# A one-layer language tower on one core: the last masks all on VectorE, the first q norms and h copies later on ScalarE, identity turns in the first pauses

### What does this kernel compute?

```python
h = take(weight.T, x) + bias
n = layernorm(h)
q, k, v = heads(n @ Wq), heads(n @ Wk), heads(n @ Wv)
scores = einsum('bhlt', l2norm(q), l2norm(k)) * sigmoid(n @ Wb + bb) * tril
h = h + (scores @ v) @ Wo
y = layernorm(h)
gate = softmax(y @ router_W.T + router_b); top 2 of 6, renormalised
h = h + (y @ base_W.T + base_b) + shared_B(shared_A(y)) + sum(gate * routed_B(routed_A(y)))
```

### What was edited?

On ScalarE, the first sequence's q norms and h copies leave the end of the step in which it is a and go into the next, in which it is b: the norms behind the second of the four k tiles, the h copies behind the fourth. The second kT copy goes ahead of the second squared q in that step too. On TensorE, identity turns are put in the steps without a b. In the drain all masks are done by VectorE, without the copies on ScalarE and the masks on GpSimd, and the orders of ScalarE, VectorE and TensorE are changed. The diff's core:

```diff
@@ GpSimd, drain
                     scale_v(a, 2)
-                    mask_copied(a, 0)
-                    mask_copied(a, 1)
                     scale_v(a, 3)
-                    mask_copied(a, 2)
-                    mask_copied(a, 3)
@@ ScalarE, run
                 def run(n, a, b, c):
+                    first_two = a and (not b or is_first(b))
                     if a:
                         square_high(a, 0)
-                        if not b:
+                        if first_two:
                             take_kT(a, 1)
                         square_high(a, 1)
-                        if b:
+                        if not first_two:
                             take_kT(a, 1)
                     if c:
                         take_y(c, 0)
                     if a:
                         take_k(a, 0)
                         take_k(a, 1)
+                    if b and is_first(b):
+                        norm_q(b, 0)
+                        norm_q(b, 1)
                     if n and is_first(n):
                         lead_norm(n)
                     if n and not b:
@@
                     if a:
                         take_k(a, 2)
                         take_k(a, 3)
+                    if b and is_first(b):
+                        keep_h(b)
@@
                         take_kT(n, 0)
-                    if a and not b:
-                        norm_q(a, 0)
-                        norm_q(a, 1)
-                        keep_h(a)
                     if b:
                         norm_2(b)
@@ ScalarE, drain
-                    copy_scores(a, 0)
-                    copy_scores(a, 1)
                     pair_rstd(b, 1)
                     pair_norm(b, 1)
                     pair_take_y(b, 1)
                     exp_logits(c, 1)
-                    copy_scores(a, 2)
                     pair_take_aw(c, 1)
-                    copy_scores(a, 3)
+                    exp_logits(b, 0)
                     pair_rstd(a, 0)
-                    exp_logits(b, 0)
                     pair_norm(a, 0)
                     pair_take_aw(b, 0)
+                    exp_logits(b, 1)
                     pair_take_y(a, 0)
-                    exp_logits(b, 1)
                     pair_rstd(a, 1)
+                    pair_norm(a, 1)
+                    pair_take_aw(b, 1)
                     exp_logits(a, 0)
-                    pair_take_aw(b, 1)
-                    pair_norm(a, 1)
-                    pair_take_aw(a, 0)
                     pair_take_y(a, 1)
                     exp_logits(a, 1)
+                    pair_take_aw(a, 0)
                     pair_take_aw(a, 1)
@@ VectorE, mask
-                    for g in range(GROUPS - 1 if is_last(b) else GROUPS):
+                    for g in range(GROUPS):
@@ VectorE, drain
                     mask(a, 0)
-                    state_out(a)
                     residual2(c, 0)
                     residual2(c, 1)
                     pair_var(b, 1)
+                    state_out(a)
                     mask(a, 1)
...
                     mask(a, 2)
-                    residual1(a, 1)
                     residual2(c, 2)
                     residual2(c, 3)
+                    residual1(a, 1)
+                    mask(a, 3)
+                    attn_out(a, 2)
                     pair_var(a, 0)
-                    mask(a, 3)
+                    gate_a(b, 0)
+                    residual1(a, 2)
+                    gate_rank(b, 0)
+                    gate_b(b, 0)
                     pair_shift(a, 0)
...
@@ TensorE, run
                     if c:
                         c_y(c, 0)
+                    if a and not b:
+                        keep_busy(cps, 5)
                     if a:
                         a_k(a, 0)
                         a_k(a, 1)
+                    if a and not b:
+                        keep_busy(cps, 4)
...
+                    if a and not b:
+                        keep_busy(cps, 4)
                     if a:
                         a_norm(a, 0)
                         a_norm(a, 1)
+                    if a and not b:
+                        keep_busy(cps, 4)
...
+                    if n and not b:
+                        keep_busy(cps, 6)
                     if n:
                         a_qk(n, "q", wq, 0)
@@ TensorE, drain
                     pair_ff(b, 0)
+                    b_heads(a, 2)
                     pair_ff(b, 1)
-                    b_heads(a, 2)
+                    b_project(a, 2)
                     pair_ff(b, 2)
-                    b_project(a, 2)
+                    b_heads(a, 3)
                     pair_ff(b, 3)
                     pair_turn(b, 0)
-                    b_heads(a, 3)
+                    b_project(a, 3)
                     pair_y(a, 0)
-                    b_project(a, 3)
-                    pe.wait_ge(score_copied, T)
-                    keep_busy(ffn[:, 3], 3)
+                    pair_low(b, 0)
+                    pe.wait_ge(masked, a.at(T * GROUPS, T * GROUPS))
+                    keep_busy(ffn[:, 3], 6)
                     pair_ff(a, 0)
                     pair_ff(a, 1)
-                    pair_low(b, 0)
                     pair_turn(b, 1)
                     pe.wait_ge(h2_ready, a.at(T, T))
-                    keep_busy(attn, 6)
-                    pair_low(b, 1)
-                    keep_busy(attn, 5)
-                    pair_turn(a, 0)
                     keep_busy(attn, 5)
                     pair_y(a, 1)
-                    pair_low(a, 0)
+                    pair_low(b, 1)
                     keep_busy(attn, 6)
                     pair_ff(a, 2)
                     pair_ff(a, 3)
-                    keep_busy(attn, 24)
+                    pair_turn(a, 0)
+                    keep_busy(attn, 9)
+                    pair_low(a, 0)
+                    keep_busy(attn, 5)
                     pair_turn(a, 1)
                     keep_busy(attn, 5)
                     pair_low(a, 1)
```

More of the change, by code:

```diff
@@ L303, in build @@
         pair_gating = sem("pair_gating")
-        score_copied = sem("score_copied")
-        masked_copied = sem("masked_copied")
         cps_out = sem("cps_out")
@@ L361, in h2_of @@
             return rows[0] if is_last(c) else h2[c.parity]
-        score_copy = [ksq[:, pair_tiles(i), :].rearrange("p t (m l) -> p (t m) l", l=P) for i in range(2)]
         def gates_of(c, p):
@@ L515, in run @@
                         scale_v(a)
[L517 to L522, removed]
                 def drain(a, b, c):
@@ L644, in pair_norm @@
                             .then_inc(pair_yn_ready, 1)
[L646 to L654, removed]
                 def turned_out(n, k):
@@ L806, in drain @@
                     take_v(a, 3)
+                    norm_k(a)
                     exp_beta(a)
-                    norm_k(a)
                     pair_norm(b, 0)
@@ L1201, in drain @@
                     mask(a, 2)
-                    residual1(a, 1)
                     residual2(c, 2)
                     residual2(c, 3)
+                    residual1(a, 1)
+                    mask(a, 3)
+                    attn_out(a, 2)
                     pair_var(a, 0)
-                    mask(a, 3)
+                    gate_a(b, 0)
+                    residual1(a, 2)
+                    gate_rank(b, 0)
+                    gate_b(b, 0)
                     pair_shift(a, 0)
[L1208 to L1211, removed]
                     gate_c(b, 0)
-                    residual1(a, 2)
+                    attn_out(a, 3)
                     gate_a(b, 1)
                     gate_rank(b, 1)
-                    attn_out(a, 3)
+                    residual1(a, 3)
                     pair_y_low(a, 0)
+                    pair_var(a, 1)
                     gate_b(b, 1)
-                    residual1(a, 3)
+                    pair_shift(a, 1)
                     gate_c(b, 1)
-                    pair_var(a, 1)
+                    residual2(b, 0)
+                    residual2(b, 1)
                     gate_a(a, 0)
                     gate_rank(a, 0)
-                    pair_shift(a, 1)
+                    pair_y_low(a, 1)
+                    residual2(b, 2)
+                    residual2(b, 3)
                     gate_b(a, 0)
                     gate_c(a, 0)
[L1227 to L1233, removed]
                     gate_a(a, 1)
@@ L1237, in drain @@
                     gate_c(a, 1)
+                    residual2(a, 0)
+                    residual2(a, 1)
                     residual2(a, 2)
@@ L1346, in b_scores @@
                             wait_for(pe, out_ready, b.at(T, -T))
[L1347 to L1351, removed]
+                    wait_for(pe, masked, b.at(T * GROUPS, GROUPS * t))
                     for m in range(KH):
@@ L1379, in b_heads @@
                     pe.wait_ge(vz_ready, b.at(T, t + 1))
[L1380 to L1384, removed]
+                    pe.wait_ge(masked, b.at(T * GROUPS, GROUPS * (t + 1)))
```

(19 more changed lines are left out.)

### Where does the old version spend its time?

One profiled execution on the slowest core, in us unless ns is written; L12 is line 12 of the kernel. 1 busy time (PEld: TensorE's weight loads), 2 busy tenths in 40 slices (PEclk: granted clock), 3 DMA queues, 4 the chain that ended last, 5 costly groups with the idle time before them and its releaser, 6 DMA issues.

```text
span 595.8 us, 16748 instructions
## 1 busy us (share of the span) xinstructions
PE 565.9 (95%) x5977; PEld 458.9 (77%) x5977; DVE 494.1 (83%) x1255; ACT 318.8 (54%) x767; POOL 260.7 (44%) x342
## 2 busy tenths in 40 slices
PE   4779999999999999999999999999999999999897
PEld 4557678787887878788787878878787887878686
DVE  4557698897979889797988979798897979889985
ACT  3673745646565564656556465655646565563321
POOL 5836454617154462715446171544627154231200
PEclk9999999999999999999999999999999999999999
DMA  4101000102020010202001020200102020010002
GB/s 139 66 10 30 28 10 13 62 1 72 2 71 1 9 61 0 70 0 70 1 11 59 0 70 0 70 1 10 60 0 70 0 70 0 0 37 1 21 19 72
DMA packets 14527, 19.18 MB, mean 32 GB/s; under 512 B 2353, under 2 KB 12450, under 8 KB 14498
## 3 DMA queue, kind: packets, MB, share of 16 engines
q1 hardware_dynamic: 11426, 10.40, 5.3%
q0 software_dynamic: 3072, 8.39, 4.9%
HBM read 10.39 MB, written 8.39 MB: 32 GB/s over the span
## 4 chain that ended last, share of the span: by engine, by line
PE 83%; DVE 10%; issue 3%; ACT 1%; POOL 1%; DMA 1%; DVEq 0%; POOLq 0%
PE fronts L1304 12%; PE score L1355 11%; PE attn L1402 10%; PE attn L1415 9%; PE score L1446 9%; PE fronts L1317 8%; DVE probs L855 6%; PE attn L1396 5%; PE score L1453 4%; PE fronts L1289 2%; PE attn L1369 2%; PE fronts L1494 1%; PE fronts L1337 1%; PE fronts L1329 1%; PE cps L1250 1%
## 5 line engine op out<-in xcount | busy, mean ns | idle before, releaser
L855 DVE TENSOR_TENSOR probs<-score,causal 128x512 f32<-128x512 f32 x252 | 156.5, 683 | 28.4 <-PE score L1355 26.7
L492 POOL TENSOR_TENSOR vz<-vraw,vscale 128x256 f32<-128x256 f32 x64 | 44.5, 725 | 102.6 <-DVE vscale L1014 102.6
L434 POOL DMA_INDIRECT rows<-table_in,idx x64 | 62.6, 978 | 27.8 <-issue 14.3
L1355 PE MATMUL score<-qeo,kT 32*128 32x256 f32 x1024 | 74.3, 404 | 0.1
L472 POOL TENSOR_SCALAR xn<-rows,rstd,nmr 128x256 f32<-128x256 f32 x30 | 16.4, 554 | 127.3 <-DVE nmr L1039 127.3
L1402 PE MATMUL attn<-probs,vz 128*32 128x128 f32 x2048 | 69.8, 277 | 2.3 <-DVE state L873 2.1
L1415 PE MATMUL attn<-wo,attnT 128*128 128x256 f32 x256 | 69.2, 393 | 0.8 <-DVE attnT L866 0.8
L1402 PEld LDWEIGHTS attn<-probs,vz 128*32 128x32 f32 x2048 | 52.9, 110 | 14.0 <-issue 14.0
L1415 PEld LDWEIGHTS attn<-wo,attnT 128*128 128x128 f32 x256 | 44.5, 189 | 16.2 <-issue 10.7
L1355 PEld LDWEIGHTS score<-qeo,kT 32*128 32x128 f32 x1024 | 46.7, 186 | 13.0 <-issue 9.9
L462 POOL TENSOR_TENSOR qsq_low<-rq,qsq_high 128x512 fp32r<-128x512 f32 x32 | 40.5, 1286 | 28.0 <-ACT qsq_high L588 28.0
(11 more groups left out here) (159 smaller groups left out, 1346.2 us busy)
## 6 DMA issues: line engine op xcount, KB each, us to landing
result<-h SPq DMA_DIRECT2D x13, 512.0 KB, 2.9
rows<-table_in,idx POOLq DMA_INDIRECT x64, 2.9
result<-h SPq DMA_DIRECT2D x4, 256.0 KB, 2.2
wff_raw<-w_ff_in SPq DMA_DIRECT2D x1, 374.0 KB
vraw<-w_vb_in SPq DMA_DIRECT2D x1, 272.0 KB, 4.2
ksq<-w_q_in SPq DMA_DIRECT2D x1, 256.0 KB, 3.7
ksq<-w_k_in SPq DMA_DIRECT2D x1, 256.0 KB, 4.0
wo<-w_o_in SPq DMA_DIRECT2D x1, 256.0 KB
```

Source lines behind the costliest of these rows:

```text
L434: nc.gpsimd.indirect_dma_start(out=rows[n.parity][:, t, :], out_offset=None, in_=table, in_offset=bass.IndirectOffsetOnAxis(ap=idx[n.parit ...
L492: nc.gpsimd.tensor_tensor(v_heads(vz[a.parity], t, 0, PAIRS), v3, s3, ALU.mult) \
L855: nc.vector.tensor_tensor(probs[t % 2][:, g].rearrange("p m e l -> p (m e) l"), score[:, g].rearrange("p m e l -> p (m e) l"), causal[:].u ...
L1355: mm = nc.tensor.matmul(score[:, g, m].rearrange("p e l -> p (e l)"), kT[b.parity][rows_, m, t * P:t * P + P], qeo[b.parity][rows_, m, t]. ...
```

### How fast was the old version?

| | us |
|---|---|
| median of 3 runs | 599.89 (597.45 to 600.12) |
| the profiled execution | 597.62 |
| its span | 595.8 |
| PE busy | 565.9 (95%) |
| DVE busy | 494.1 (83%) |
| ACT busy | 318.8 (54%) |
| POOL busy | 260.7 (44%) |

### What did the forecast say?

At the head the kernel is bound by a chain through GpSimd, not by TensorE. A head loss of 7.7 us less 3 us from the drain makes it 4.7 us slower: 604.6 us, 8 in 10 between 600.5 and 608.0.

### Faster or slower?

Slower: a run takes 1.1% more time than it did.

With the change the kernel takes 605.04 us (median of 4 runs, 603.58 to 607.25) against 598.67 us (median of 4 runs, 597.43 to 600.12): 1.0112 times as long, 95% interval 1.0082 to 1.0141. The profiled execution took 603.58 us, with a span of 601.3 us against 595.8: 5.5 us more. The runs of the kernel before fall into two groups: of 14 timed beside the experiments, nine took 597.44 to 598.73 us at a mean granted clock of 0.996 to 0.999, and five 599.84 to 600.15 at 0.991.

A forecast was written before the change was run, and what follows sets the result against it.

The forecast's parts named there:

- The head: Where the change acts: later h copies delay gather, subtractions and q norm product by 6.2 us, plus 1.5; loss 7.7 us.
- TensorE's earlier start on the k turns: At the head: this gain is lost in the wait for the q norm product; no size of its own.
- The clock behind the pause: Behind TensorE's pause of some 8 us at the head: score products run slower, adding 1.5 us.
- That the loss stays: Behind the head: TensorE is busy nearly throughout, so the loss of 7.7 us is not won back.
- The drain: Ahead of the last feed-forward products: eight identity turns, one turn, one low-rank product go; with shorter gate order, maybe 3 us.
- a shorter order of the gates: In the drain: counted with the products that go toward a gain of 3 us; no size of its own.
- The sum: Whole kernel: net 4.7 us slower, predicted time 604.6 us.
- The way to the other side: Head wait mostly refilled at full clock, losing 3 us; drain gives 6; 597 us; faster by over 0.5% given 0.07.

### Why was the prediction right, and where its sizes were off?

**The main cause.** The change puts the first sequence's four h copies on ScalarE behind work that doesn't need to precede them, and the third sequence's gather on GpSimd waits for them, because it overwrites the rows that they copy. In GpSimd's order the two subtractions for the second sequence's q norm product stand behind that gather. The copies end 6.3 us later (47.52 us for 41.23), so the subtractions do (56.01 for 49.78), and TensorE, with nothing else in its order, waits 7.62 us. This was shown from both ends: with the copies alone put back, and the q norms left late, the kernel took 594.75 us for 605.04; with the subtractions put ahead of the gather, and copies and norms left late, 597.71 us.

**The head, predicted at 7.7 us: 6.2 for later copies and 1.5 for the clock.** Measured 7.5: 6.1 for the wait and 1.4 for the clock. The end of the copies was put at about 47.5 us (47.52), the end of the subtractions 8.55 us behind them (8.49) and TensorE's pause at some 8 us (7.62). The prediction also said that TensorE's earlier start on the k turns (transposes of k) would be lost in the wait, and it was: they start 1.7 us earlier and nothing of it is left behind the wait. So the forecast was right here by its mechanism and by its size.

**The clock behind the pause, predicted at 1.5 us.** Measured 1.4: with 66 identity turns (products of the identity with itself that nothing needs) in the wait, it ended at the same time, the clock stayed up, and the next step began 1.38 us earlier. The kernel before had a clock fall of about this size in the same step (a group of score products took 2.09 us there for 1.15), but it lay ahead of the subtractions' end, for which TensorE still waited 0.47 us; so nothing was to be set off against the 1.5. The Trainium skill, "TensorE: Matmul & The Clock Gate", Part 1, calls the throttled clock the default state that activity releases. The traces agree: 0.50 granted from 50 us, within the wait, through the first 3 us of work behind it, 1.00 where identity turns fill the same wait.

**That the loss stays.** It was argued that TensorE, busy nearly throughout behind the head, would give nothing back. Measured: the first product of a step is 7.50 us late in the step after the wait, at 70 us of the kernel before, and 7.50 at the start of the drain, at 523 us. No slack absorbed it.

**The drain, predicted to give 3 us.** This term was over-sized: the drain gave 2.0 us by the traces. With all of ScalarE's head put back, and the new drain kept, the kernel took 596.11 us, 2.5 less than the kernel before by medians and 1.8 by spans. The prediction counted what leaves TensorE's order ahead of the last feed-forward products: net eight identity turns, one turn and one low-rank product. By the chain of waits these are 0.9, 0.4 and 0.9 us, 2.2 together, of which 2.0 came. The 0.2 that is missing is all that shows, net, of everything else ahead of these products, the four more masks on VectorE among it, whose 2.4 us of VectorE's time the prediction left out of its sum. The identity turns were priced at 0.14 us by their recorded lengths, which overlap, for 0.11 by the chain. The other 0.5 to 0.7 us were left to a shorter order of the gates and did not come: from the start of the last feed-forward products to the end of the span both kernels take 10.1 us.

**The sum, predicted at 4.7 us.** The spans differ by 5.5 us, the medians by 6.4. Of the 0.8 between prediction and spans the drain is 1.0 too much gain, the head 0.2 too much loss. The 0.9 between spans and medians is not explained by the traces; the profiled execution was the fastest of the changed kernel's four. That the forecast time, 604.6 us, lies only 0.4 from the measured 605.04 is luck: the median of before that the 4.7 were added to, 599.89 of three runs, came out 1.2 lower, at 598.67, with one run more.

**The way to the other side** was that the wait be mostly refilled at full clock and the drain give 6 us. Neither came: TensorE had nothing to do for 7.62 us, and the drain gave 2.0 us, a third of the 6.

### What carries over to other kernels?

Before work is moved later on an engine that isn't the bottleneck, follow its last reader, and also whoever waits to overwrite what it reads: here copies with 1.35 us of work and a reader (the residual) that could wait held a gather, and the gather held, by nothing but its place in GpSimd's order, a subtraction on TensorE's path. A change of one order often mixes a good move with a bad one: the late q norms, with the second kT copy moved ahead, shorten a pause from 2.36 to 0.78 us and spare a clock fall, the late copies cost 9.1 us by spans, and only moved apart do they show it. With the copies alone put back the kernel took 594.75 us, less than the 598.64 of the kernel before. Filling a wait with products that nothing needs keeps the clock up but doesn't end the wait: it gave back 1.4 us of 7.5 here.

### What did the runs show of the hardware?

In the run with the subtractions ahead of the third gather, VectorE's two running sums of the state, 128 x 128 elements with both inputs in SBUF, took 5.11 us in the step behind that gather's. Its timeline on VectorE:

```profile
76.33 5.11 DVE L859 TENSOR_TENSOR state<-state 128x128 f32<-128x128 f32 x2
```

and on GpSimd at the same time:

```profile
75.25 2.53 POOL L458 TENSOR_TENSOR qsq_low<-rq,qsq_high 128x512 fp32r<-128x512 f32 x2
77.73 2.76 POOL L477 TENSOR_TENSOR rows<-rows,bias_tok 128x256 f32<-128x256 f32 x4
```

The first of the two, from 76.33 to 80.74 us, took 4.41 us, the longest of that run's 32 such sums; the median is 0.66, and in the kernel before none took over 1.66. It ends 0.25 us behind the last of GpSimd's two-input operations, which end at 80.49. TensorE waited 3.24 us for VectorE, and the clock fell to 0.71 of full speed between 84 and 88 us.

The drain of the kernel before has a second case: at 560.68 us VectorE's gden, 128 x 2 elements with both inputs in SBUF, took 1.25 us for a median of 0.16 beside one of GpSimd's masks, and ended 0.02 us behind it. In the changed kernel, whose GpSimd has no masks in the drain, none of its 19 took over 0.33.

That VectorE is held by GpSimd's operands is the reading. How long it is held is open: in the kernel before, the second running sum of the same step took 0.70 us at 77.03 beside GpSimd's sums of rows and bias, through which the sum of 4.41 us waited in the other run. The Trainium skill, "GPSIMD Engine Reference", section 1, says that GpSimd's SBUF interfaces are shared with VectorE, with contention for VectorE instructions that have two SBUF inputs; the trace agrees as far as the stretches coincide.
